# A gated cross-attention block with ternary feed-forward: scores, masks and sums of squares reordered at three seams

### Which function is being tuned?

```python
x = x + jnp.tanh(g_xattn[0]) * xattn(_layernorm(x), ctx, ctx, mask, Wq, bq, Wk, bk, Wv, bv)
x = x + jnp.tanh(g_ffn[0]) * ffn(_layernorm(x), w_up, w_down)

def xattn(query, key, value, mask, ...):
    Q, K, V = query @ Wq.T + bq, key @ Wk.T + bk, value @ Wv.T + bv      # split in 16 heads
    scores = jnp.einsum('bhqd,bhkd->bhqk', Q, K) / sqrt(8)
    scores = jnp.where(mask == 0, -jnp.inf, scores)
    return jnp.einsum('bhqk,bhkd->bhqd', jax.nn.softmax(scores), V)     # heads joined again

def ternary_linear(x, w):
    alpha = jnp.mean(jnp.abs(w))
    w_t = jnp.sign(w) * (jnp.abs(w) > 0.5 * alpha)
    x_norm = x / (sqrt(mean(x * x)) + 1e-8)
    return x_norm @ w_t.T                       # its value; w + (w_t - w)

def ffn(x, w_up, w_down):
    return ternary_linear(gelu(ternary_linear(x, w_up)), w_down)
```

### Which lines change?

Nothing of the arithmetic changes, only the order and where scores are put; some matmuls on the identity (warm_up) whose result nobody reads are added.

- Prologue, scores: two spare pairs (banks 0 and 1, and 2 and 3 of ps_k) instead of one hold scores by query. The maxima are taken in the order (0,0), (1,0), (0,1), (1,1), (2,0), then all four normalisations of quad 2, then (2,1); before, two normalisations stood ahead of (1,1) and two ahead of (2,0). V's preparation of quad 1 moves behind the scores (2,0).
- Prologue, VectorE: the mask's conversion goes behind the first normalisation and the second quad's moments; the copy of the first transposed x moves from ScalarE to VectorE; the gated bias goes ahead of the maxima.
- Prologue, GpSimd: each half of the padding of k_rows waits for a quad's normalisation.
- Quad 7: VectorE computes the scale before the next maximum, and two of the four y between the last two maxima.
- Feed-forward: the first add_squares goes ahead of the last division; in the last stage the sum of squares goes between the two batches of the first down.

```diff
@@ -252,9 +252,10 @@
         first_tasks = ((CT, 0, ps_p[:]), (KP, 0, k_bank[1]), (XT, 0, k_bank[0]), (QP, 0, k_bank[3]),
                        (VP, 0, k_bank[2]), (CT, 1, k_bank[0]), (XT, 1, k_bank[1]), (KP, 1, ps_p[:]))
 
-        by_vector = ((CT, 1), (XT, 1))
-
-        spare_pair = ps_k[:, 2 * 512:4 * 512]
+        by_vector = ((XT, 0), (CT, 1), (XT, 1))
+
+
+        spare_pair = [ps_k[:, 2 * n * 512:2 * (n + 1) * 512] for n in range(2)]
 
 
         def by_dimension(ap):
@@ -409,11 +410,14 @@
                 cols = slice(n * PAIRS * R * NB * KV // 2, (n + 1) * PAIRS * R * NB * KV // 2)
                 pool.memset(k_rows[1][:, cols].bitcast(F32), 0.0).then_inc(pad_ok[1], 1)
 
+
             pool.wait_ge(power_ok, 3)
             deviations(0)
-            pool.memset(ones[:], 1.0).then_inc(ones_ok, 1)
+            pool.wait_ge(xn_ok, NB)
             pad_keys(0)
             deviations(1)
+            pool.memset(ones[:], 1.0).then_inc(ones_ok, 1)
+            pool.wait_ge(xn_ok, 2 * NB)
             pad_keys(1)
             pool.wait_ge(expb_ok, 1)
             exp_biases(0, 0)
@@ -706,19 +710,19 @@
                 elif (task, q) == (XT, 0):
                     pe.wait_ge(wt_ok, 2)
                 elif (task, q) == (QP, 0):
-                    pe.wait_ge(maskf_ok, 1)
-                    pe.transpose(ps_o[0:KV, 0:B], mask_rows_f[:], ident[0:B, 0:B]).then_inc(maskt_ps, 1)
                     pe.wait_ge(bias_ok, 1)
                     warm_up(2)
                 elif (task, q) == (VP, 0):
                     pe.wait_ge(wt_ok, 3)
                 elif (task, q) == (XT, 1):
+                    pe.wait_ge(maskf_ok, 1)
+                    pe.transpose(ps_o[0:KV, 0:B], mask_rows_f[:], ident[0:B, 0:B]).then_inc(maskt_ps, 1)
                     pe.wait_ge(k_ok, 1)
                     warm_up(2)
                 prepare(task, q, 0, q, bank)
                 if (task, q) == (CT, 0):
                     warm_up(3)
-            warm_up(4)
+            warm_up(6)
 
             def first_of_quad(npar, times):
                 pe.wait_ge(first_ok[npar], 16 * (R + 1 + PAIRS) * times)
@@ -731,32 +735,34 @@
 
             first_of_quad(0, 1)
             by_query(0, 0, 0)
+            pe.wait_ge(ct_ok, 2)
+            pe.wait_ge(xt_ok, 2)
+            by_query(1, 0, 0, spare_pair[0])
             pe.wait_ge(k_ok, 2)
             prepare(QP, 1, 0, 1, ps_p[:])
             rest_of_quad(0, 1)
             pe.wait_ge(v_ok, 1)
-            by_query(0, 0, 1, spare_pair)
+            by_query(0, 0, 1, spare_pair[1])
             pe.wait_ge(max_ok, 1)
-            by_query(1, 0, 0)
+            by_query(1, 0, 1)
+            pe.wait_ge(ones_ok, 1)
+            pe.wait_ge(expb_ok, 1)
+            warm_up(4, ps_o)
             pe.wait_ge(ident_b_ok, 1)
-            pe.wait_ge(expb_ok, 1)
-            pe.wait_ge(max_ok, 2)
+            pe.wait_ge(max_ok, 3)
             turn_maxima(0).then_inc(maxt_ps, 1)
             diag_of_quad(0, 1)
             by_key(0, 0)
             pe.wait_ge(rowof_ok, 1)
             pe.wait_ge(maxrows_ok, 1)
             shift()
-            pe.wait_ge(max_ok, 3)
-            by_query(1, 0, 1)
-            pe.wait_ge(q_ok, 2)
-            prepare(VP, 1, 0, 1, ps_p[:])
-            pe.wait_ge(ones_ok, 1)
             for n in range(2):
                 pe.matmul(ps_o[:, n * S:(n + 1) * S], ones[:], ones[:], start=True, stop=True)
             pe.wait_ge(max_ok, 4)
             turn_maxima(1).then_inc(o_ps, O0)
             by_query(2, 0, 0)
+            pe.wait_ge(q_ok, 2)
+            prepare(VP, 1, 0, 1, ps_p[:])
             pe.wait_ge(max_ok, 5)
             by_query(2, 0, 1)
 
@@ -831,6 +837,7 @@
                         pe.wait_ge(ternt_ok, 2)
                         turn_y(0)
                     if ahead == 0 and b == 3:
+                        warm_up(2)
                         pe.wait_ge(ylo_ok, 1)
                         turn_y(1)
                         up(0, 0)
@@ -838,6 +845,8 @@
                         if b == 1:
                             first_of_quad(pars[3], k + par + 1)
                         by_query((b + 3) % NB, pars[3], 0)
+                    if ahead == 0 and b == 2:
+                        warm_up(4)
                     pe.wait_ge(att_ok, t + 1)
                     if b == 0:
                         pe.wait_ge(v_ok, q + 1)
@@ -864,7 +873,7 @@
                                    start=True, stop=True)
                 mm.then_inc(ssq_ps, 1)
 
-            def down(q, par, n, last=False):
+            def down(q, par, n, last=False, between=None):
 
 
                 pe.wait_ge(gelu_ok, GELU0 + FC * (q + 1))
@@ -872,6 +881,8 @@
                     pe.wait_ge(res_ok, RES0 + NB * (q - 1) + 2 * (n + 1))
                 bank = k_bank[n] if last else ps_q[:, n * 512:(n + 1) * 512]
                 for b in (2 * n, 2 * n + 1):
+                    if between and b == 2 * n + 1:
+                        between()
                     for c in range(FC):
                         mm = pe.matmul(bank[:, (b % 2) * D:(b % 2 + 1) * D],
                                        act_h[par][:, c, b * S:(b + 1) * S], wd_t[:, c, :],
@@ -886,11 +897,15 @@
                     turn_y(q + 2)
                 if first:
                     turn_back(B)
-                down(q, par, 0, not ahead)
-                if first:
-                    pe.wait_ge(att_ok, B + 1)
-                sum_squares(q, par)
-                down(q, par, 1, not ahead)
+                if ahead:
+                    down(q, par, 0)
+                    if first:
+                        pe.wait_ge(att_ok, B + 1)
+                    sum_squares(q, par)
+                    down(q, par, 1)
+                else:
+                    down(q, par, 0, True, lambda: sum_squares(q, par))
+                    down(q, par, 1, True)
 
             def stages(eng, step):
                 step(0, 0, 2, True)
@@ -923,8 +938,8 @@
                     dve.tensor_scalar(xn[:, b, :], xs[:, q * NB + b + 1, :], moments[:, b, 0:1],
                                       rstd[:, b:b + 1], ALU.subtract, ALU.mult).then_inc(xn_ok, 1)
 
-            def maximum(t, b, u, banks=ps_q[:]):
-                dve.wait_ge(s_ps, PAIRS * t + u + 1)
+            def maximum(t, b, u, banks=ps_q[:], nth=None):
+                dve.wait_ge(s_ps, PAIRS * t + u + 1 if nth is None else nth)
                 dve.tensor_reduce(neg_max[b % 2][:, 2 * u:2 * u + 2, 0:R],
                                   banks.rearrange("p (r c) -> p r c", r=2)[:, :, 0:R * KV]
                                   .rearrange("p r (n k) -> p r n k", n=R),
@@ -961,26 +976,29 @@
             moments_of_x(0)
             dve.wait_ge(ld_mask_all, 16)
             dve.tensor_scalar(masked[:], mask_all[:], 0.0, MASKED_SCORE, ALU.is_equal, ALU.mult).then_inc(masked_ok, 1)
-            dve.wait_ge(ld_masks, 16)
-            dve.tensor_copy(mask_rows_f[:], mask_rows[:]).then_inc(maskf_ok, 1)
             dve.wait_ge(rstd_ok, 1)
             for b in range(NB):
                 dve.tensor_scalar(xn[:, b, :], xs[:, b + 1, :], moments[:, b, 0:1],
                                   rstd[:, b:b + 1], ALU.subtract, ALU.mult).then_inc(xn_ok, 1)
-            measure_x(1, ld_x[1], 1, range(NB))
+            measure_x(1, ld_x[1], 1, range(2))
+            dve.wait_ge(xt_ps, 1)
+            dve.tensor_copy(xn_t[:], k_bank[0]).then_inc(xt_ok, 1)
+            measure_x(1, ld_x[1], 1, range(2, NB))
             dve.wait_ge(stats_ok, 2 * NB)
             moments_of_x(1)
+            dve.wait_ge(ld_masks, 16)
+            dve.tensor_copy(mask_rows_f[:], mask_rows[:]).then_inc(maskf_ok, 1)
             dve.tensor_reduce(row_sum[:], ident[:].rearrange("p (r c) -> p c r", r=R)[:, 0:R], AX.X, ALU.add) \
                 .then_inc(rowsum_ok, 1)
             dve.memset(mean_gap[:], 0.0).then_inc(gelu_ok, GELU0)
             dve.memset(xs[:, 0, :], 0.0).then_inc(x2_ok, X20)
-            dve.wait_ge(maskt_ps, 1)
-            dve.tensor_scalar(exp_bias[:], ps_o[0:KV, 0:B], 0.0, MASKED_EXP, ALU.is_equal, ALU.mult).then_inc(expb_ok, 1)
             normalise(1, range(NB))
 
             dve.wait_ge(v_ps, 1)
             dve.wait_ge(ct_ps, 2)
             dve.tensor_copy(context_t[:].rearrange("p b k -> p (b k)"), k_bank[0][:, 0:NB * KV]).then_inc(ct_ok, 1)
+            dve.wait_ge(maskt_ps, 1)
+            dve.tensor_scalar(exp_bias[:], ps_o[0:KV, 0:B], 0.0, MASKED_EXP, ALU.is_equal, ALU.mult).then_inc(expb_ok, 1)
             dve.wait_ge(q_ps, 1)
             dve.wait_ge(xt_ps, 2)
             dve.tensor_copy(xn_t[:], k_bank[1]).then_inc(xt_ok, 1)
@@ -990,17 +1008,16 @@
             dve.wait_ge(rowsum_ok, 1)
             dve.tensor_copy(row_of[:], row_sum[:].rearrange("p (n o) -> p n o", o=1).to_broadcast([128, R, KV])) \
                 .then_inc(rowof_ok, 1)
-            dve.wait_ge(maxzero_ok, 2)
-            maximum(0, 0, 0)
             dve.wait_ge(tanh_ok, 1)
             dve.wait_ge(ld_v_bias, 16)
```

(24 more changed lines are left out.)

### What did one profiled run look like?

How to read it: one execution, slowest core, us unless ns; L and a number is a source line. 1 busy time by engine, 2 the same in 40 slices (tenths; PEclk the granted TensorE clock), 3 DMA queues, 4 the chain that set the end, 5 groups by cost and what they waited for, 6 DMA issues and landing times.

```text
span 237.8 us, 7177 instructions
## 1 busy us (share of the span) xinstructions
PE 216.9 (91%) x2754; PEld 153.1 (64%) x2754; DVE 179.5 (75%) x465; ACT 151.6 (64%) x253; POOL 55.0 (23%) x64
## 2 busy tenths in 40 slices
PE   7988699999999999999999997887887899999994
PEld 7664365665665565575575555454566799999994
DVE  7599668787877878887877868888484757787572
ACT  6434277667767776867667576557498477577640
POOL 7649501111020120120120000490301410122232
PEclk9999799999999999999999999999799799999999
DMA  7445251125023023121210211000000011111012
GB/s 163 112 130 158 74 168 46 39 66 125 31 96 94 22 82 100 36 70 44 57 64 11 52 42 44 3 4 0 3 0 3 1 44 47 45 44 37 7 48 88
DMA packets 19372, 13.69 MB, mean 58 GB/s; under 512 B 2944, under 2 KB 17176, under 8 KB 19352
## 3 DMA queue, kind: packets, MB, share of 16 engines
q1 hardware_dynamic: 18616, 12.77, 18.9%
q10 hardware_dynamic: 736, 0.66, 1.0%
HBM read 4.88 MB, written 2.10 MB: 29 GB/s over the span
## 4 chain that ended last, share of the span: by engine, by line
PE 71%; DVE 18%; issue 6%; SPq 1%; DMA 1%; POOL 1%; DVEq 0%; POOLq 0%
PE ps_o L689 12%; PE ps_q L876 11%; PE ps_k L668 10%; PE ps_q L660 9%; DVE neg_max L928 6%; PE ps_o L696 4%; PE ps_k L781 3%; PE ps_k L782 3%; DVE xn L923 3%; PE ps_o L863 3%; PE ps_p L652 3%; PE ps_p L644 2%; PE ps_k L681 2%; PE ps_p L647 2%; PE ps_p L772 2%
## 5 line engine op out<-in xcount | busy, mean ns | idle before, releaser
L555 ACT ACTIVATE probs<-ps_k,exp_bias_quad 120x1024 f32<-120x1024 f32 x64 | 68.5, 1112 | 39.3 <-PE ps_k L681 39.3
L928 DVE TENSOR_REDUCE neg_max<-ps_q 128x8 bf16<-128x960 f32 x63 | 72.7, 1155 | 17.7 <-PE ps_q L660 17.5
L689 PE MATMUL ps_o<-probs,v_blocks 120*32 120x128 f32 x1024 | 35.4, 280 | 4.6 <-DVE att L940 4.6
L689 PEld LDWEIGHTS ps_o<-probs,v_blocks 120*32 120x32 f32 x1024 | 26.6, 111 | 18.8 <-DVE att L940 16.9
L668 PE MATMUL ps_k<-q_diag,k_all 32*120 32x512 f32 x256 | 37.4, 655 | 0.0
L660 PE MATMUL ps_q<-k_rows,q_pairs 64*128 64x480 f32 x126 | 30.4, 479 | 2.9 <-DVE neg_max L928 2.5
L876 PE MATMUL ps_q<-wd_t,act_h 128*128 128x128 f32 x224 | 28.6, 282 | 0.0
L876 PEld LDWEIGHTS ps_q<-wd_t,act_h 128*128 128x128 f32 x224 | 26.8, 195 | 0.1
L681 PEld LDWEIGHTS ps_k<-max_rows,row_of 4*120 4x120 bf16 x512 | 13.4, 131 | 17.0 <-issue 13.8
L590 ACT ACTIVATE act_h<-ps_k 128x512 f32<-128x512 f32 x32 | 16.7, 602 | 11.6 <-PE ps_k L782 11.6
L392 POOL TENSOR_TENSOR rstd<-var_eps,minus_half 128x4 f32<-128x4 f32 x8 | 8.2, 1028 | 59.7 <-DVE var_eps L917 59.7
(11 more groups left out here) (142 smaller groups left out, 336.4 us busy)
## 6 DMA issues: line engine op xcount, KB each, us to landing
xs<-in_x SPq DMA_DIRECT2D x8, 256.0 KB, 3.2
context_in<-in_ctx SPq DMA_DIRECT2D x8, 240.0 KB, 3.5
k_rows<-k_all SPq DMA_DIRECT2D x64, 30.0 KB, 2.2
q_diag<-q_all SPq DMA_DIRECT2D x29, 64.0 KB, 1.9
q_pairs<-q_all SPq DMA_DIRECT2D x14, 128.0 KB
out<-xs SPq DMA_DIRECT2D x7, 256.0 KB, 2.3
q_pairs<-q_all ACTq DMA_DIRECT2D x2, 128.0 KB
wu_raw<-in_L_ffn_w_up SPq DMA_DIRECT2D x1, 256.0 KB, 3.1
```

Source lines behind the costliest of these rows:

```text
L555: act.activation(probs[b % 2][:, 2 * u:2 * u + 2].rearrange("p r n s -> p (r n s)"), ps_k[0:KV, u * 1024:(u + 1) * 1024], ACT.Exp, bias=ex ...
L689: mm = pe.matmul(ps_o[32 * j:32 * j + 32, u * S:(u + 1) * S], v_blocks[par][:, b, h, :], probs[b % 2][:, h // R, h % R, :], start=(a == 0) ...
L928: dve.tensor_reduce(neg_max[b % 2][:, 2 * u:2 * u + 2, 0:R], banks.rearrange("p (r c) -> p r c", r=2)[:, :, 0:R * KV] .rearrange("p r (n k ...
```

### How long did it take before?

| | us |
|---|---|
| median of 3 runs | 243.16 (240.78 to 244.26) |
| time of the profiled execution | 239.59 |
| its span in the trace | 237.8 |

### What happened to the run time?

Change in run time: -4.3%.

The changed kernel took 230.66 us (median of 4 runs, 230.44 to 231.58); before, beside it, took 241.97 us (239.97 to 244.26). The ratio is 0.9566, with a 95% interval of 0.9479 to 0.9654: faster by 4.3%. The time lies 0.8 us under the lower end of the forecast range. Its profiled execution took 231.58 us with a span of 229.8 us, against 239.59 us and 237.8 us before: 8.0 us between the traces, 11.3 us between the medians.

The account below looks back on a forecast made before the run. The prediction took TensorE to bound the kernel (91% busy, 71% of the chain of waits). Its terms, 2.5 + 2.3 + 3.2 + 0.4 = 8.4 us off 243.16, gave 234.8 us, range 231.5 to 239.0.

Parts of the forecast that it names:

- four terms: Gains at the attention's loop, quad 7, first sum of squares and end: 2.5 + 2.3 + 3.2 + 0.4 = 8.4 us.
- Into the attention's loop: Prologue: TensorE's 1.87 us wait and half-clock products by key shrink; of some 4 us, 2.5 counted, loop stands at sixth maximum.
- Quad 7: Attention's quad 7: two of four y move into VectorE's waits; 1.0 us less wait and 1.3 us of clock, 2.3 together.
- First sum of squares: Feed-forward: squares added before the last division; the 2.56 us wait and 1.8 us of half clock go, net 3.2 us.
- the 1 us that was to come back: First sum of squares: GpSimd's roots and the next squares, now due earlier, take about 1 us back.
- The end: Kernel's end: last sum comes 0.9 us earlier, but the final residual still needs the last down product; gain 0.4 us.
- The way to no gain: Clock falls at sixth maximum and second quad's sum of squares (about 4 us moves), padding holds up key transfers: 241 us.

Follow-up runs that it names:

- the changed kernel's second trace: The changed kernel, unchanged, run again on the chip of the kernel without its fills: 230.50 us (230.37 to 231.27, 4 runs), before 239.68 us, ratio 0.9636.

### Why the prediction put the gain too low: by a size, not by the mechanism

The main cause of the measured gain is that three waits of TensorE were taken away together with the fall of its clock behind them, in about equal parts. With the kernel of before unchanged but for fills in its waits (4 to 10 matmuls on the identity, whose result nobody reads), the time fell from 239.3 to 234.9 us: 4.4 us are the clock. The changed kernel takes 230.5 us: the other 4.4 us are the waits themselves. The spans say the same: 237.8 us before, 233.0 with fills, 228.8 in the changed kernel's second trace (229.8 in its first).

**The step that failed: the clock's share was sized from one execution and taken off a slower one.** The forecast summed four terms, 8.4 us, from one trace, whose execution took 239.59 us, with about 4 us of clock in them, and subtracted them from the median of 243.16 us. That gave 234.8, where 230.66 was measured. In that trace the clock cost 5.2 us, by an estimate from its mean granted clock of 0.978 over 237.8 us (10.5 us at half clock, of which half is lost). Executions of before about as slow as that median lost more, by the same estimate: 6.8 us at 242.88 us and 10.2 us at 244.62 us. The change gives all of it back, as its own clock is 0.998 to 1.00. For the executions behind the 243.16 us themselves no clock is on record. Further runs of before had medians of 239.3 to 239.7 us and reached from 236.4 to 251.5 us; those of the changed kernel reached from 230.4 to 231.6. Taken from 239.59 us the same 8.4 us give 231.2, which is already under the range of 231.5 to 239.0 us.

**Why before scatters.** TensorE's clock falls behind a wait in one execution and not in the next. In 43 executions of before, of 236.4 to 251.5 us, the mean granted clock goes down as the time goes up, with few exceptions, from 0.992 to 0.932. The span times that clock, an estimate of the span at full clock, stays at 232.7 us (231.9 to 233.1 in all but two); that is 3.8 to 34 us at half clock, half of which is lost. In the traces, behind TensorE's wait of 1.88 us for the maxima the clock fell to 0.50 with the kernel of before and not with quad 7's part alone; behind the 1.44 us for y it fell with the kernel of before and not with the prologue's part alone; behind the 2.56 us for the first sum of squares it fell for some 3.7 us in one trace and for over 6 us in another; and once it fell behind 1.14 us. With the waits filled, three of four executions lay within 0.2 us of each other; with the waits gone all of them lie within 1.3 us. The Trainium skill's page "TensorE: Matmul & The Clock Gate", section "What's actually happening", says that a gate sets the array's clock to 1.2 or 2.4 GHz by how busy TensorE has been, and that it looks at this in free-running periods which do not start with the kernel. The traces agree with the two levels (0.50 and 1.00). Falls that differ between executions of the same waits would follow from such periods; no run here tests that.

**Into the attention's loop: 2.5 us forecast, 2.7 in the first pair of traces, 3.6 with the changed kernel's second.** TensorE's wait of 1.87 us became 0.19 us and the products by key take 1.13 us instead of 2.08. The forecast expected the loop to stand at the sixth maximum behind slow normalisations. It stands there only 0.35 us, since all four took 1.14 us together, in a place where GpSimd stood idle for 0.93 us; before, each pair took 1.54 to 1.62 us beside GpSimd's padding and additions. The other moves ahead of the first scores gave 0.7 us, which the forecast did not count: the scores came at 16.22 us in the second trace and at 16.90 before (the products with V at 27.61 instead of 31.22). The first trace does not show this (17.12 us): in it ten early matmul records on the identity took 2.34 us, 0.84 us more than in the second. The profile gives a clock of 1.00 for both, and what slowed them stays open. With this part alone the kernel took 235.4 instead of 239.7 us. At full clock 1.8 us of that are the order (a span of 230.9 instead of 232.7 us by the estimate above), and the rest is clock.

**Quad 7: 2.3 us forecast, 2.5 in the traces.** Two of the four y went into VectorE's waits as forecast. TensorE's wait for y is 0.36 instead of 1.44 us, and products with V take 1.08 instead of 1.93 us. Of the 2.5 us only about 1.0 is the order: from the scores of quad 7 to the first up product it is 10.4 us with the prologue's part alone, where the clock stayed up, and 9.4 us with all parts. The rest, 1.5 us where the forecast had 1.3 for the half clock, is a fall that happens only at times. With this part alone the median fell by 2.2 us from 239.3, with an interval that holds zero; by span times clock its ten executions are 1.0 us shorter (231.7 instead of 232.7 us).

**First sum of squares: 3.2 us forecast, 2.4 in the traces.** The wait of 2.56 us and the half clock behind it (put at 1.8 us) went as forecast; less the 1 us that was to come back they make 3.4, not 3.2. What comes back was put at about 1 us and is 1.7: from the third quad's up product to the fourth's it is 8.4 us, where the later quads take 6.8. GpSimd's two roots of the last batch (1.08 and 1.01 us) now stand ahead of the root of the first mean square, so the residual of the first quad is late, TensorE's second down waits for it (0.86 us), and the squares that are added behind the residual are late too (0.33 us); the other 0.5 us is not put down to a wait. With this part alone the kernel took 236.6 instead of 239.7 us; 1.1 us of that is the order, by span times clock.

**The end: 0.4 us forecast, 0.4 in the traces.** The last root comes earlier, and the last residual waits 0.40 us for its down product.

**The sum.** That the four terms came to 8.4 us and the first pair of traces to 8.0 is partly luck: the loop's term was too small and the squares' term too large, and the first trace of the changed kernel started 0.9 us late. With its second trace the parts are 3.6, 2.5, 2.4 and 0.4 us, 9.0 us of span with rounding. At full clock the three parts alone are 1.8, 1.0 and 1.1 us, and the whole change is 4.0 us (232.7 to 228.7), so the waits add up and only the clock is a draw.

**The way to no gain did not come about.** The sixth maximum holds TensorE for 0.35 us and the second sum of squares for 0.33 us, and the clock falls behind neither. GpSimd's later padding did not make the first scores late either (16.22 us).

### What carries over to other kernels?

A wait of the critical engine has two prices, its own length and the half clock that may follow it, and the second is a draw: a trace shows one draw only. Read the mean granted clock of every execution, not only of the profiled one: here the span times the clock stayed within 1.2 us in 41 of 43 executions whose times lay up to 15 us apart, and it told a gain of 1.0 us that the times alone left open. Take the terms of a sum and the time that they are subtracted from out of the same execution, and widen the range to the good side where the change closes the waits that make the runs scatter. Fills that fit a wait give back the clock's part alone (4.4 us here), and made no measurable difference where the wait was gone (230.66 us without, 230.50 with). Fills that are too long cost time: with 46 matmuls in place of 26 the span was 237.2 us in place of 233.0, both with the clock at 1.00.

### What did the runs show of the hardware?

- TensorE's granted clock fell to 0.50 behind waits as short as 1.14 and 1.44 us, in some executions, for 3.3 to about 7 us; it also stayed at 1.00 behind waits of 1.15, 1.44 and 1.88 us.
- Span times mean granted clock was 231.9 to 233.1 us in 41 of 43 executions of one kernel, with clocks of 0.932 to 0.992.
- A float32 matmul of the 128x128 identity on itself is two matmul records in the trace and adds about 0.22 us back to back (4 took 1.05 us, 6 took 1.50).
- Ten such records near the start of the kernel took 1.50 us in one execution and 2.34 us in another, both at a granted clock of 1.00 in the profile; the changed kernel's span differed by 1.0 us.
- Four normalisations of 128x128 took 1.14 us together on VectorE in the trace after; two took 1.62 us while GpSimd filled memory.
